# Causal attention: the row-maximum pass spread evenly over a group's key tiles, and q and k loaded earlier

### Which function is being tuned?

```python
q, k, v = split(x @ w_in.T)                       # heads: 16 x 16
att = einsum('bhqd,bhkd->bhqk', q, k) / 4
att = where(tril, att, 0.0)
att = softmax(att, axis=-1)
out = einsum('bhqk,bhkd->bhqd', att, v) @ w_out.T
# ffn: r = sigmoid(xr @ W_r.T); k = relu(xk @ W_k.T)**2; r * (k @ W_v.T)
# xr, xk: mixes of x and x shifted by one token
```

### What does the change do?

The pieces were split over the four slots by a table: 8, 16 and 16 pieces in the first three slots (in the third one only in its first 30 of 48 head steps), and 40 in the last one, over all its 64 head steps. Now each of the 40 steps has two pieces, one behind its first and one behind its third score tile. Of the 80, 42 are made in the group before (40 earlier). The shift of slots 0 and 1 of the next group is turned at other steps. Next group's q and k are loaded as soon as all scores of the group before are made, ahead of the third slot's shift rows; v is loaded at the place where all three were. The first group's q and k, which were loaded whole in the second batch's first chunk, are loaded chunk by chunk from the first batch on.

```diff
-HEAD_START = PIECE0[2] + 16
-SLOT_PIECES = {0: (HEAD_START, PIECE0[3]), 1: (PIECE0[3], PIECE0[3] + 16),
-               2: (PIECE0[3] + 16, PIECES), 3: (0, HEAD_START)}
-SLOT_SPREAD = {0: 16, 1: 32, 2: 30, 3: 64}
+AHEAD_FROM = 19
+HEAD_START = PIECES - 2 * AHEAD_FROM
...
-SHIFT_AT = {(3, 5): 0, (3, 11): 1, (1, 2): 2, (2, 8): 3}
+SHIFT_AT = {(3, 3): 0, (3, 10): 1, (1, 2): 2, (2, 8): 3}
...
+def piece_at(u, kt, half):
+    ahead, f = divmod(HEAD_START + 2 * (KT0[u] + kt) + half, PIECES)
+    return f, ahead
...
-    def load_group(self, sp, i, p):
+    def load_scores(self, sp, i, p, cols=slice(0, T)):
...
-                sp.dma_start(self.q_op[rows, p].bitcast(F32),
-                             self.parts_in[Q_PARTS[r], 0, i, p, e]).then_inc(self.q_loaded[p], 16)
...
+                sp.dma_start(self.q_op[rows, p, :, cols].bitcast(F32),
+                             self.parts_in[Q_PARTS[r], 0, i, p, e][:, :, cols]).then_inc(self.q_loaded[p], 16)
...
+    def load_values(self, sp, i, p):
+        sp.dma_start(self.v_sb[:, p], self.v_in[i, p]).then_inc(self.v_loaded[p], 16)
...
+            def load_chunk(c):
+                if c == 0:
+                    sp.wait_ge(ops.consts_set, 7)
+                sp.wait_ge(parts_stored[c % 2], CREDIT + (c // 2 + 1) * PARTS_STORED)
+                ops.load_scores(sp, 0, 0, slice(c * CH, (c + 1) * CH))
...
+                    if c > 0 and not last:
+                        load_chunk(c - 1)
                     if last and c == 0:
+                        load_chunk(NCH - 1)
...
-                        ops.load_group(sp, 0, 0)
+                        ops.load_values(sp, 0, 0)
...
             def group(i, p, first=False, last=False):       # SyncE
+                if not last:
+                    if not first:
+                        sp.wait_ge(scores_ready, (i * 2 + p) * SLOTS)
+                    ops.load_scores(sp, i + p, 1 - p)
                 if not first:
                     keep_normed(i - 1 + p, 1 - p, NCH - 1)
                 place_shift(p, 2, unit_of(i, p, 2))
                 if not last:
                     sp.wait_ge(out_ready, unit_of(i, p, 0) + 1)
-                    ops.load_group(sp, i + p, 1 - p)
+                    ops.load_values(sp, i + p, 1 - p)
...
                         for at in range(GH):                 # TensorE
                             score_tile(u, kt, at, i, p, first, last)
-                            if at % 2 == 0 and not (nxt and last):
-                                for hs in range(kt * GH + at, kt * GH + at + 2):
-                                    for f in pieces_of(u, hs):
-                                        ops.score_piece(pe, ps_m, MRING, f, 1 - p if nxt else p, (G + (nxt > 0)) * PIECES)
+                            f, ahead = piece_at(u, kt, at // 2)
+                            if at % 2 == 0 and not (ahead and last):
+                                if ahead and f == 0:
+                                    pe.wait_ge(q_loaded[1 - p], ops.loaded(1 - p, i + 1 + p))
+                                    pe.wait_ge(k_loaded[1 - p], ops.loaded(1 - p, i + 1 + p))
+                                ops.score_piece(pe, ps_m, MRING, f, 1 - p if ahead else p, (G + ahead) * PIECES)
```

More of the change, by code:

```diff
@@ L230, in load_group, with loaded @@
                 rows = slice(e * HALF + r * HD, e * HALF + (r + 1) * HD)
-                sp.dma_start(self.q_op[rows, p].bitcast(F32),
-                             self.parts_in[Q_PARTS[r], 0, i, p, e]).then_inc(self.q_loaded[p], 16)
-                sp.dma_start(self.k_op[rows, p].bitcast(F32),
-                             self.parts_in[K_PARTS[r], 1, i, p, e]).then_inc(self.k_loaded[p], 16)
+                sp.dma_start(self.q_op[rows, p, :, cols].bitcast(F32),
+                             self.parts_in[Q_PARTS[r], 0, i, p, e][:, :, cols]).then_inc(self.q_loaded[p], 16)
+                sp.dma_start(self.k_op[rows, p, :, cols].bitcast(F32),
+                             self.parts_in[K_PARTS[r], 1, i, p, e][:, :, cols]).then_inc(self.k_loaded[p], 16)
+    def loaded(self, p, groups):
+        return (groups + (NCH - 1 if p == 0 else 0)) * self.LOADS
+    def load_values(self, sp, i, p):
         sp.dma_start(self.v_sb[:, p], self.v_in[i, p]).then_inc(self.v_loaded[p], 16)
@@ L384, in batch @@
                         sp.dma_start(x_in[:, 1 - par], x_tiles[n + 1]).then_inc(x_loaded[1 - par], 16)
+                    if c > 0 and not last:
+                        load_chunk(c - 1)
                     if last and c == 0:
+                        load_chunk(NCH - 1)
                         for i in range(2):
-                            sp.wait_ge(parts_stored[i], CREDIT + b * (NCH // 2) * PARTS_STORED)
                             sp.wait_ge(v_stored[i], CREDIT + b * (NCH // 2) * SUB * 16)
-                        sp.wait_ge(ops.consts_set, 7)
-                        ops.load_group(sp, 0, 0)
+                        ops.load_values(sp, 0, 0)
                     sp.wait_ge(v_pad_ready, (n + 1) * 2)
@@ L665, in pieces @@
                                 pe.wait_ge(ops.consts_made, 10)
-                                pe.wait_ge(ops.q_loaded[0], ops.LOADS)
-                                pe.wait_ge(ops.k_loaded[0], ops.LOADS)
+                                pe.wait_ge(ops.q_loaded[0], ops.loaded(0, 1))
+                                pe.wait_ge(ops.k_loaded[0], ops.loaded(0, 1))
                             ops.score_piece(pe, ps_m, 1, f, 0, 0)
@@ L1010, in group @@
                 for u in range(NCH):
-                    nxt = NCH if u == NCH - 1 else 0
-                    base = (G + (nxt > 0)) * PIECES
                     for hs in range(key_tiles(u) * GH):
-                        if not (nxt and last):
-                            for f in pieces_of(u, hs):
-                                ops.reduce_piece(dve, ps_m, MRING, f, base)
-                                ops.after_piece(dve, f, unit_of(i, p, nxt), base, f + 1 == PIECES)
+                        f, ahead = piece_at(u, hs // GH, hs % GH // 2)
+                        if hs % 2 == 0 and not (ahead and last):
+                            base = (G + ahead) * PIECES
+                            ops.reduce_piece(dve, ps_m, MRING, f, base)
+                            ops.after_piece(dve, f, unit_of(i, p, NCH * ahead), base, f + 1 == PIECES)
                         if NORM_AT <= hs < NORM_AT + NORM_STEPS and not (first and u == 0):
@@ L1134, in group @@
                 G = i * 2 + p
-                pe.wait_ge(q_loaded[p], (i + 1) * ops.LOADS)
-                pe.wait_ge(k_loaded[p], (i + 1) * ops.LOADS)
+                pe.wait_ge(q_loaded[p], ops.loaded(p, i + 1))
+                pe.wait_ge(k_loaded[p], ops.loaded(p, i + 1))
                 for u in range(NCH):
@@ L1139, in group @@
                     pe.wait_ge(shift_loaded[u % 2], (G * (NCH // 2) + u // 2 + 2) * SHIFTS)
-                    if nxt and not last:
-                        pe.wait_ge(q_loaded[1 - p], (i + 1 + p) * ops.LOADS)
-                        pe.wait_ge(k_loaded[1 - p], (i + 1 + p) * ops.LOADS)
                     for kt in range(key_tiles(u)):
```

### What did one profiled run look like?

The page is one execution under the profiler, slowest core; times in us unless marked ns, Lnnn a source line. Parts: engine busy times, 40 slices in busy tenths (PEclk is TensorE's granted clock), DMA queues, the critical chain, the costliest instruction groups (busy, mean ns, idle before and its releaser), DMA issues.

```text
span 1323.6 us, 26029 instructions
## 1 busy us (share of the span) xinstructions
PE 1163.2 (88%) x8192; PEld 596.3 (45%) x8192; DVE 858.6 (65%) x1185; ACT 723.5 (55%) x1521; POOL 364.9 (28%) x723
## 2 busy tenths in 40 slices
PE   3999599698999899989898989998899898999988
PEld 2665355343544354434443444444434444444434
DVE  6566387485578567846685689466857784678412
ACT  1534133266556665666466657555666575657652
POOL 6121013242224212422242233312431333133201
PEclk9999799799888988889898999787989897978999
DMA  2658843236003600450036006300450063002123
GB/s 87 220 163 178 203 146 125 80 39 99 6 2 49 94 6 2 53 89 6 4 47 96 6 2 77 66 6 4 61 81 6 3 74 68 6 5 71 37 68 100
DMA packets 51439, 83.87 MB, mean 63 GB/s; under 512 B 5728, under 2 KB 35424, under 8 KB 47200
## 3 DMA queue, kind: packets, MB, share of 16 engines
q1 hardware_dynamic: 50144, 77.88, 28.9%
q0 software_dynamic: 1152, 4.19, 1.0%
HBM read 43.78 MB, written 33.55 MB: 58 GB/s over the span
## 4 chain that ended last, share of the span: by engine, by line
PE 55%; DVE 9%; issue 9%; ACT 3%; DMA 2%; POOL 1%; SPq 1%; DVEq 0%; ACTq 0%; POOLq 0%
PE ps_o L1097 18%; PE ps_s L1083 18%; PE ps_m L254 8%; DVE part_max L271 8%; PE ps_o L1107 3%; PE ps_m L1129 2%; ACT probs L949 2%; DMA v_sb<-vpad_d 2%; PE ps_m L261 2%; PE ps_s L1072 2%; PE ps_s L1062 1%; PE ps_s L1073 1%; POOL after L244 1%; DVE turned L987 1%; ACT shift_t L930 1%
## 5 line engine op out<-in xcount | busy, mean ns | idle before, releaser
L271 DVE TENSOR_REDUCE part_max<-ps_m 128x2 f32<-128x1024 f32 (+1 forms) x600 | 616.1, 1061 | 291.2 <-PE ps_m L254 149.8
L949 ACT ACTIVATE probs<-ps_s 128x512 f32<-128x512 f32 (+3 forms) x1280 | 597.5, 534 | 288.6 <-PE ps_s L1083 282.1
L1083 PE MATMUL ps_s<-q_op,k_op 50*128 50x512 f32 (+3 forms) x1280 | 466.3, 455 | 31.6 <-ACT probs L949 17.1
L254 PE MATMUL ps_m<-k_op,q_op 48*128 48x512 f32 (+3 forms) x1200 | 362.5, 446 | 58.3 <-DVE part_max L271 49.4
L1083 PEld LDWEIGHTS ps_s<-q_op,k_op 50*128 50x128 f32 x1280 | 226.8, 202 | 301.4 <-ACT probs L949 200.4
L1097 PE MATMUL ps_o<-probs,v_sb 128*32 128x512 f32 (+3 forms) x2560 | 324.5, 582 | 5.5 <-POOL probs L897 5.5
L897 POOL TENSOR_SCALAR_AFFINE_SELECT probs<-probs 128x128 f32<-128x128 f32 x512 | 145.1, 295 | 420.4 <-ACT probs L949 411.2
L254 PEld LDWEIGHTS ps_m<-k_op,q_op 48*128 48x128 f32 x1200 | 177.3, 204 | 109.2 <-DVE part_max L271 95.1
L864 POOL TENSOR_TENSOR diag_weight<-ident,masked_weight 128x2048 f32<-128x2048 f32 x32 | 115.5, 3610 | 150.8 <-ACT masked_weight L916 150.8
L261 PE MATMUL ps_m<-mask,pick 64*128 64x128 bf16 (+1 forms) x940 | 97.4, 222 | 0.5 <-issue 0.5
L1097 PEld LDWEIGHTS ps_o<-probs,v_sb 128*32 128x32 f32 x2560 | 52.3, 112 | 84.4 <-issue 47.4
(11 more groups left out here) (81 smaller groups left out, 773.3 us busy)
## 6 DMA issues: line engine op xcount, KB each, us to landing
parts_d<-parts SPq DMA_DIRECT2D x32, 512.0 KB, 4.7
q_op<-parts_d SPq DMA_DIRECT2D x48, 256.0 KB, 15.0
k_op<-parts_d SPq DMA_DIRECT2D x48, 256.0 KB, 16.8
vpad_d<-v_pad SPq DMA_DIRECT2D x32, 256.0 KB, 3.2
v_sb<-vpad_d SPq DMA_DIRECT2D x8, 1024.0 KB, 27.4
x_in<-x SPq DMA_DIRECT2D x8, 512.0 KB, 4.9
ffn_d<-ffn SPq DMA_DIRECT2D x8, 512.0 KB, 3.1
attn_t<-normed SPq DMA_DIRECT2D x128, 32.0 KB, 2.0
```

The source lines that it names most:

```text
L254: last = pe.matmul(ps_m[:, f % ring * 2 + e, 0:width], self.q_op[rows, p, j, q0:q0 + P], self.k_op[rows, p, j, pc * CH:pc * CH + width], s ...
L271: dve.tensor_reduce(both, ps_m[:, bank:bank + 2, 0:width], AX_X, ALU.max).then_inc(self.piece_reduced, 1)
L949: act.activation(probs[:, slot % PRING, 0:width], ps_s[:, bank_of("scores", slot, first, last), 0:width], ACT.Exp).then_inc(probs_ready, 1)
L1083: pe.matmul(ps_s[:, bank_of("scores", slot, first, last), 0:CH - q0], k_op[rows, p, h % 2, kt * P:(kt + 1) * P], q_op[rows, p, h % 2, u * ...
```

### How long did it take before?

| | |
|---|---|
| timed runs | 1327.03, 1318.27, 1324.67 us; median 1324.67 us |
| the profiled execution's own time | 1325.29 us |
| its span | 1323.6 us |
| TensorE matmul busy | 1163.2 us (88%) |
| VectorE busy | 858.6 us (65%) |
| ScalarE busy | 723.5 us (55%) |
| GpSimd busy | 364.9 us (28%) |
| mean granted TensorE clock | 0.914 |

### Faster or slower?

Run time went down by 3.6%.

The changed kernel took 1269.88 us, median of 10 runs (1265.28 to 1276.86), beside 1323.16 us for the kernel before, also 10 runs (1307.27 to 1332.64). The ratio is 0.9641, with a 95% interval of 0.9600 to 0.9683: 3.6% faster, about 47 us. A ratio compares the fast runs of both kernels alone, so it is not exactly the quotient of the two medians. The profiled execution took 1265.29 us, its span is 1263.7 us, and the mean granted clock is 0.929 (0.914 before).

The account below looks back on a forecast made before the run. TensorE was taken to bound the stage changed. From 1325 us, 28 us came off for the even spread and 14 us for the first group's chunked load, and 6 us was added for worse collisions: 1289 us, range 1266 to 1312.

Parts of the forecast that it names:

- the even spread of the pieces: Last slot, second stage: two pieces a step remove TensorE's waits at pairs, 4 us off each of seven groups, 28 us.
- loading each next group's q and k earlier: At each group's start, where the loop jumps back: the load filling the DMA engines collides worse, adding 6 us.
- The third term: Tokens' stage: with three of four chunks loaded early, 14 us of TensorE's 17.9 us wait for q and k goes.
- the loop's jump: At a group's start, where the loop jumps back: TensorE was said to stall 3.9 us even without a load.
- The stall of 4.29 us without a releaser: In the load's stretch of the kernel before: TensorE stood 4.29 us, cited as ground for the 6 us of collisions.
- the forecast's start at 1325 us: Whole kernel before the change: the time of 1325 us from which the prediction's terms were taken.
- The clock, named as the widest uncertainty: TensorE's granted clock, full at 1.00: it was 0.50 for stretches of up to 20 us, after stalls.
- The rival of the third slot's shift rows: Rows queue behind q and k (about 25 us); slot begins about 33 us in, so should land in time; no separate chance.

### Why the number was right and most of its terms were not

The prediction was 1289 us, with 1266 to 1312 as range, and the changed kernel took 1269.88 us (before: 1323.16 us). The second stage works through eight groups of four heads, 0 to 7. The slots named here are a group's four chunks of 512 queries, 0 to 3, with 4, 8, 12 and 16 key tiles; a piece is a part of the row-maximum pass, scores made by TensorE and reduced by VectorE. The loop over the groups jumps back at the end of every second one. The steps of the prediction that failed are two terms of its sum: the even spread of the pieces was to bring 28 us, and loading each next group's q and k earlier was to cost 6 us. Put into the kernel before alone, the spread brought 3 us; taken out of the whole change, the earlier load was worth 21 us. The third term, the first group's load in chunks, was to bring 14 us and brought 24 us alone.

**The main cause** of the 3.6% is the placement of the loads, in two parts of about equal size.

1. The first group's load in chunks. Loaded whole, TensorE stood for 17.9 us before the first piece. In chunks, three of four were there already, and that wait is gone. The second stage starts 16.4 us earlier in the changed kernel's trace, and with this part alone the kernel took 1299.89 us beside 1318.34 us (ratio 0.9816, interval 0.9761 to 0.9871, which is 17 to 32 us). The prediction took 14 us; the mechanism was right, the size low.

2. The groups' earlier load. The prediction counted it as a cost: it looked at the loop's jump, where a collision with the load would be dear. That happened: at the start of two groups TensorE stood for 7.8 and 9.6 us, and with the late load for 1.6 and 1.3 us. What it missed is what the old place cost, and it had the row for it. It took a stall of 3.9 us as the loop's jump without a load. That stall lies in slot 2, at 570.8 to 574.7 us, where the load held the DMA engines; the jumps stood for 2.1 and 3.4 us. In all, 16.7 us of stalls lay under the load in slot 2 of the kernel before. The stall of 4.29 us without a releaser, which the prediction did see in the load's stretch, was one of them and was read as part of a collision that would only move.

With the load put back to its old place in otherwise the same kernel, slot 2 takes 37.9 us instead of 31.5, and the kernel 1291.17 us instead of 1269.88. Two causes are in these 21 us. In groups 2, 4 and 6 TensorE stalls for 3.8 to 4.4 us with no releaser. In groups 1, 3 and 5 it waits 1.9 to 2.4 us for k itself, because the even spread needs the next group's k already in slot 2. So part of what the earlier load won is a need that the spread had made; the earlier load without the spread was not tried. With 64 of 2048 columns loaded at the old place both are gone: slot 2 fell to 31.5 us and the kernel to 1253.30 us. Of these 38 us the early load wins 21. Most of the rest is at the jumps: slot 0 takes 13.8 us in the mean with the early load and 11.6 us with the 64 columns, or 13 us over six groups.

The profile names no releaser for the stalls of the first kind. But in each of the 48 stalls of this kind over 1.5 us, from group 1 on in all traces, a 16 KB packet of an instruction queue lands 1.3 to 2.4 us before TensorE goes on, and in none of the five waits for k does one. With the dependence on the load's volume this makes code arriving late the reading with the evidence on its side; no row ties that queue to TensorE by name. The Trainium skill, page "Runtime: NRT & Kernel Launch", section "Instruction fetch mechanics", says that each sequencer fetches its code by a DMA queue of its own, and that a taken branch to code outside the window already fetched has to wait for a fetch. The trace agrees for the jump, with 3.4 us of stall there in the kernel before, when no load ran.

**The even spread** was worth 28 us in the prediction and came to 0.2% by itself (ratio 0.9978, interval 0.9940 to 1.0015). Its mechanism was right for slot 3: the waits of 0.7 to 0.9 us at pairs of pieces in slot 3, about five a group, are gone, and the slot went from 57.5 to 52.1 us. What ate it up was not in the sum. With the new positions, one of the small VectorE steps that make the maximum falls on GpSimd's diag_weight, a tensor_tensor of 3.61 us, at the start of slot 1, and another at the start of slot 3. Each is held until GpSimd is done (2.5 to 3.3 us instead of 0.17 us, 15 times in the changed kernel), and TensorE waits 3.6 to 4.0 us and 2.2 us for the reductions behind them. Slot 1 grew from 23.5 to 28.0 us. With the same steps made at once, out of GpSimd's way, the spread alone took 1286.89 us (ratio 0.9748), and the whole change 1234.97 us instead of 1269.88. So the spread with the steps at once is worth 2.5% (33 us), near the 28 us of the prediction, and the kernel as changed hardly gets it. This gain comes in slot 3; slot 1 stayed at 27.3 us, because in three of six groups another VectorE operation, the division of the outputs, then meets diag_weight and takes 3.87 us instead of 0.42 us. In the other three slot 1 took 25.3 to 25.5 us, still some 2 us more than before, with waits of 1.0 us for reductions. That the spread puts too many pieces into slot 1 is no rival: it had two a step before as well.

**The total** came out near by luck, because two errors cancelled: 25 us too much for the spread, and 27 us too little for the groups' load, of which the sign was wrong. With the 10 us that the first load gave beyond its term, the gain becomes 48 us instead of 36, beside about 47 measured. From the forecast's start at 1325 us that gives 1277 us; the 7 us left are not a term of the change, and the runs of the kernel before alone spread from 1307 to 1333 us. The clock, named as the widest uncertainty, did not run against it (mean 0.929, before 0.914), but it is part of every term: in groups 1 to 6 a long stall mostly went with 7 to 14 us at half clock, so removing 3 us of idle time in slot 2 took some 6 us off it.

**The rival** of the third slot's shift rows queued behind q and k did not come true: no such wait stands among the second stage's waits beyond one of 3.6 us at its very start, which was there before.

### What carries over to other kernels?

A stall with no releaser during a large load can be a price of the load's place. Before moving the load, find by its time where each such stall lies, look at what lies under the load now and at its new place, and try it with a fraction of the volume at the old place to learn what the traffic costs. When a change uses data earlier, check when the load of it lands. When work is re-spaced, list which small VectorE operations will run during long GpSimd ones, because an operation of 0.17 us can take as long as what it meets. Measure the parts of a change on their own: a right total says little about its terms.

### What did the runs show of the hardware that I had not expected?

- VectorE operations held by a GpSimd tensor_tensor of 3.61 us: a tensor_tensor with two operands in SBUF (0.17 us became 2.7 to 3.1 us, and 0.42 us became 3.87 us) and a tensor_scalar from SBUF to SBUF (0.17 us became 2.5 to 3.3 us). Reductions from PSUM (1.22 us) and the 32x32 transposes (0.70 us) kept their time beside it. The Trainium skill, page "SBUF — State Buffer", section "SBUF: two separate sides", names as those that take the lock operations with two SBUF inputs (beside a GpSimd operation that reads SBUF, as diag_weight does) and operations in a 2-port mode of VectorE; that the tensor_scalar ran in such a mode is not shown by a row.
- Short waits need not cost clock, and longer stalls mostly went with a low one: in the kernel before, slot 3 of groups 3 and 5 had five waits of 0.7 to 0.9 us each and was at full clock (1.00) throughout, while a single stall of 4.3 us in slot 2 of the same groups came with 7 and 10 us at half clock. Low clock also occurred with no long stall ahead of it, as at the start of slot 1 and at the end of slot 3 in groups 1 and 6, behind a wait of 0.7 us, so this is a tendency and not a rule.
- The jump of the loop cost TensorE a stall of 2.1 to 3.9 us at the end of every second group in all these kernels; a second one behind it grew from 1.3 and 1.6 us to 7.8 and 9.6 us when a load of 3 MB was issued at the same moment.
- A load of 3 to 4 MB also stalled TensorE in code without a jump, by 1.8 to 4.3 us once in each of groups 2 to 6 of the kernel before, and each time a 16 KB packet of an instruction queue landed 1.5 to 1.8 us before TensorE went on.
